# A Mamba-2 layer with a memory and a binary MLP on one core: y laid out with channels on the partitions

## The chip, the cores and the metric

The kernel runs on one core of a Trainium2 chip. The metric is the device time of one execution in microseconds, the median of several runs. The core's engines are TensorE (PE, with its weight loads shown as PEld), VectorE (DVE), ScalarE (ACT), GpSimd (POOL) and SyncE (SP, which issues most DMAs here). Each engine works through its own queue in order. They meet only at semaphores.

## The reference, cut to what matters

The input x is 16 sequences x 256 tokens x 128 features, f32. For each sequence:

```
xn   = rmsnorm(x)
z, xBC, dt = split(xn @ in_w.T)            # 256, 512 and 4 columns
xBC  = silu(causal_conv4(xBC) + conv_b)    # -> xs (4 heads x 64), B (128), C (128)
dt   = softplus(dt + dt_bias);  dA = exp(-exp(A_log) * dt)
h_t  = h_{t-1} * dA_t + (dt_t * xs_t) outer B_t ;   y_t = h_t . C_t
y    = y + D_param * xs
y    = rmsnorm(y * silu(z)) * gnorm_w ;  y = y @ out_w.T          # 128 features
scores = sigmoid(relu(y @ scorer_w1.T) @ scorer_w2.T)
pool = the (at most 50) highest-scored tokens with score > 0.5, as summ_w vectors
y    = y + gate * attention(y @ q_w.T, pool @ k_w.T, pool @ v_w.T)
r    = x + y
```

followed by a three-layer MLP with weights of +1 and -1 (128 doubled, 512, 512, 128), and the residuals. The scan over time is computed as attention within the sequence: two blocks of 128 tokens, scores C.B times a decay exp(cum_t - cum_s), times dt * xs.

## The kernel before, in words

All data of one sequence are two blocks of 128 tokens (j = 0, 1), 256 channels of y (4 heads of 64) and 128 features. The loop runs over b, one sequence a step, sixteen steps; `last_step` is the sixteenth with the tail of the pipeline behind it. The program is software-pipelined by hand: step b does the scan of sequence b, the projections and the convolution of b + 1, the norm of b + 2, output projection and scorer of b - 1, selection of the pool for b - 2, logits for b - 3, retrieval and output for b - 4. What each engine does in a step is an explicit list of calls (`step` in each engine's block), and that list is the order; waits are counts on named semaphores.

TensorE's list in a step is x_by_token, layer3(b-1), gated_T(b-1), norm_T(b+1), retrieve(b-4), dt_proj(b+1), out_proj(b-1), scores, segment 0, layer1, y_T, conv_proj, key_T, segment 1, scorer, layer2, segment 2, gather, z_proj(b+1), cum, logits, layer2, pool_vectors, recur part 0, layer2, recur part 1, attention_T(b-3), recur part 2, scorer_row.

The parts that matter here:

- `recur` (L459 to L473): y of a sequence, tokens on the partitions. The stationary operand is the mixed score matrix of a head, `mix` (128 source tokens x 128 target tokens), the moving one `dtx`, dt * xs (128 tokens x 64 channels of the head). Token block 0 takes one matmul a head, block 1 two, so twelve in all, f32. The result fills PSUM bank 6 (`pY`) as tokens x channels.
- `gated` on VectorE (L1129): ysum = pY + xD, where xD = D_param / 2 * xs was made on GpSimd by `skip_x` (L1381) from the token-major copy `xtok`; then yg = ysum * zg, with zg from z_gate.
- `squares` on ScalarE (L826): two operations with an accumulated sum along the channels, giving `ss` per token; `rms` on GpSimd (L1424): three small operations to rstd.
- `gated_T` (L475) and `gated_T_out` (L832): four TensorE transposes of yg into PSUM, and a ScalarE copy to `ygT`, which `out_proj` (L484) takes as stationary operand. `y_out` (L837) scales the projected rows by rstd.
- `z_proj` (L405): z with tokens on the partitions, six f16 matmuls (a high and a low part of each operand).
- `norm_T`, then ScalarE `xT_high` and VectorE `xT_low`, then `dt_proj`: the normalised input of b + 1, transposed and split into two f16 parts.
- `softplus` on GpSimd (L1385): a chain of some 20 small operations that starts once ScalarE's `exp_dt` is ready. Behind it in GpSimd's queue stand norm, keep_onehot, final, split_cum and base_sum, ending before the next scale_x.
- `conv_silu` (L1100) writes `xbc`, xs, B and C with channels on the partitions, already before this change. x_by_token transposes its xs half for `dtx`.

Of the kernel before, what the change touches and what calls it, by code (L numbers as in the profile page):

```python
# [44 lines left out]
NUMS = {"-1/2": -0.5, "1/2": 0.5, "eps": EPS, "-1": -1.0, "1": 1.0, "2": 2.0, "1/8": 0.125, "1/DI": 1.0 / DI,  # L45
        "rms eps": EPS * (2 * WS) ** 2, **{f"atanh{i}": 2.0 / (2 * i + 1) for i in range(ATANH_TERMS)}}


def layer_kernel(nc, x, norm_w, in_w, conv_w, conv_b, dt_bias, A_log, D_param, gnorm_w, out_w,
# [10 lines left out]
    with ctx:  # L60
# [27 lines left out]
        dpar_bc = sb("dpar_bc", [P, HEADS])  # L88
# [34 lines left out]
        dhalf = sb("dhalf", [P, DI])  # L123
# [32 lines left out]
        xbc = sb("xbc", [P, CB, T])  # L156
        zth = sb("zth", [P, TJ, DI])
        zg = sb("zg", [P, TJ, DI])
        xtok = sb("xtok", [P, TJ, DI])
        dtx = sb("dtx", [P, TJ, DI])  # L160
        xD = sb("xD", [P, TJ, DI])
        decay = sb("decay", [P, 3, HEADS, P])
        mix = sb("mix", [P, 3, HEADS, P])
        ysum = sb("ysum", [P, TJ, DI])
        yg = sb("yg", [P, TJ, DI])
        ysq = sb("ysq", [P, TJ, DI], bf16)
        ss = sb("ss", [P, 2])
        rt = sb("rt", [P, 2])
        rstd = sb("rstd", [P, 2])
        ygT = sb("ygT", [P, TJ, T])  # L170
# [56 lines left out]
        def pR(r):  # L227
# [11 lines left out]
            "decay_ready", "mix_ready", "y_done", "ysum_ready", "yg_ready", "ss_ready",  # L239
            "rstd_step", "rstd_ready", "ygT_done", "ygT_ready", "yo_done", "y_ready", "yT_done",  # L240
# [31 lines left out]
        N_IN, N_W, N_SMALL, N_MLP = 3, 9, 8, 3  # L272
# [71 lines left out]
        def _(pe):  # L344
# [45 lines left out]
            def conv_proj(n, par, half):  # L390
                dst = pB if half else pA
                if half == 0:
                    pe.wait_ge(S["raw_ready"], n + 1)
                elif has(n, -1):
                    pe.wait_ge(S["xtok_ready"], n)
                    if has(n, -2):
                        pe.wait_ge(S["ygT_ready"], n - 1)
# [7 lines left out]
            def z_proj(n, par):  # L405
                pe.wait_ge(S["conv_step"], 12 * n + 6)
                for j in range(TJ):
                    o = pA[:, j * DI:(j + 1) * DI]
                    t = slice(j * P, (j + 1) * P)
# [12 lines left out]
            def x_by_token(b):  # L422
                pe.wait_ge(S["xbc_ready"], 2 * b + 1)
                pe.wait_ge(S["conv_step"], 12 * b + 12)
                for j in range(TJ):
                    for k in range(2):
                        nc.tensor.transpose(pB[:, j * DI + k * P:j * DI + (k + 1) * P], xbc[:, k, j * P:(j + 1) * P],  # L427
                                            ident[:, :]).then_inc(S["xtok_done"], 1)

            def scores(b):  # L430
# [5 lines left out]
                mm(pG[:, 0:T], xbc[:, 2, 0:P], xbc[:, 3, :], start=True, stop=True).then_inc(S["g_done"], 1)  # L436
                mm(pG[:, T:T + P], xbc[:, 2, P:T], xbc[:, 3, P:T], start=True, stop=True).then_inc(S["g_done"], 1)

            def segment(b, k):
# [4 lines left out]
                if k == 0:  # L444
                    pe.wait_ge(S["ysum_ready"], b)
# [12 lines left out]
            def recur(b, parts=(0, 1, 2)):  # L458

                if 0 in parts:  # L460
                    pe.wait_ge(S["mix_ready"], 3 * b + 3)
                    pe.wait_ge(S["x_scaled"], 2 * b + 1)
                    for h in range(HEADS):
                        c = slice(h * HD, (h + 1) * HD)
                        mm(pY[:, c], mix[:, 0, h, :], dtx[:, 0, c], start=True, stop=True)  # L465
                for h in range(HEADS):
                    if 1 + h // 2 in parts:
                        c = slice(h * HD, (h + 1) * HD)
                        o = pY[:, DI + h * HD:DI + (h + 1) * HD]
                        mm(o, mix[:, 1, h, :], dtx[:, 0, c], start=True, stop=False)  # L470
                        last = mm(o, mix[:, 2, h, :], dtx[:, 1, c], start=False, stop=True)  # L471
                if 2 in parts:
                    last.then_inc(S["y_done"], 1)  # L473

            def gated_T(b):  # L475
                pe.wait_ge(S["yg_ready"], b + 1)
                if has(b, 1):
                    pe.wait_ge(S["xtok_ready"], b + 2)
                for k in range(2):
                    for j in range(TJ):  # L480
                        nc.tensor.transpose(pB[:, k * T + j * P:k * T + (j + 1) * P], yg[:, j, k * P:(k + 1) * P],
                                            ident[:, :]).then_inc(S["ygT_done"], 1)

            def out_proj(b):  # L484
                pe.wait_ge(S["ygT_ready"], b + 1)
# [4 lines left out]
                for j in range(TJ):  # L490
                    o = pO[:, j * D:(j + 1) * D]
                    mm(o, ygT[:, 0, j * P:(j + 1) * P], out_wT[:, 0, :], start=True, stop=False)  # L492
                    mm(o, ygT[:, 1, j * P:(j + 1) * P], out_wT[:, 1, :], start=False, stop=True).then_inc(S["yo_done"], 1)
# [79 lines left out]
            def logits(r):  # L573
# [5 lines left out]
                elif r == NB - 2:  # L579
                    pe.wait_ge(S["ygT_ready"], NB)  # L580
# [21 lines left out]
            def retrieve(r):  # L602

                pe.wait_ge(S["atT_ready"], r + 1)
                if r == NB - 4:
                    pe.wait_ge(S["ysum_ready"], NB)
# [76 lines left out]
            def last_step(b, par, half):  # L683

                x_by_token(b)
                gated_T(b - 1)
                layer3(b - 1)
                scores(b)
# [3 lines left out]
                out_proj(b - 1)  # L692
# [13 lines left out]
                gated_T(b)  # L706
                layer2(b, 1, (0,))
# [825 lines left out]
```

## Time and profile before

| | |
|---|---|
| runs | 424.95, 426.28, 427.61 us; median 426.28 |
| profiled execution | 426.15 us, span 424.4 us |
| busy share of the span | PE 89%, PEld 65%, DVE 73%, ACT 60%, POOL 71% |
| mean granted TensorE clock | 0.944 |
| x_by_token of the first and of the last step | 32.5 and 373.3 us |

The span is the time from the first to the last instruction. Busy shares are averages over setup, sixteen steps and tail. Matmul records overlap: a matmul's record is longer than the distance to the next one's start, so the cost of one in a full queue is read from the distance of starts. An f32 matmul is recorded as two (x2), one for each of its two passes. A granted clock of 1.00 is 2.4 GHz, one of 0.50 is 1.2 GHz. "[0.29 <-DVE xT_lo L1071]" means 0.29 us of idle time before the instruction, ended by that instruction on VectorE.

### The profile page before, as it was taken

To read this page: it belongs to the slowest core of one execution; us is meant where nothing else is said; L and a number is where in the kernel's file an instruction comes from. 1 tells how busy PE (TensorE), PEld (TensorE's weight loads), DVE (VectorE), ACT (ScalarE), POOL (GpSimd) and SP (SyncE) were. 2 spreads that over 40 slices of the span, in tenths; PEclk is the share of its full clock that TensorE was granted. 3 is DMA by queue.
4 is the path that set the end of the run, shared out by engine and by line. 5 is a ranking of instruction groups with operands and counts; after the bars stand their busy time and mean duration, and the time that the engine had idled before them with its cause. 6 is when DMAs were issued, how large, how long until landed. Compare 5 with 4: busy or idle time off the path is not lost. (4 is left out here: it accounts for less than half of the span.)

```text
span 424.4 us, 9088 instructions
## 1 busy us (share of the span) xinstructions
PE 376.6 (89%) x2744; PEld 277.6 (65%) x2744; DVE 308.0 (73%) x807; ACT 256.4 (60%) x723; POOL 302.9 (71%) x820
## 2 busy tenths in 40 slices
PE   2278989897999999899999999999999999999895
PEld 1145757576676768686767767676767677767663
DVE  2876858586969787777879696878877786855431
ACT  2234666656757676657676675767675767664531
POOL 5985875746758878787878788887878787744352
PEclk9956989898999999999999999999999999999955
DMA  5100000000000101001000000010000000000000
GB/s 122 48 1 15 1 15 9 8 1 15 2 14 2 28 0 27 2 2 28 2 27 2 27 2 27 2 29 2 14 2 3 14 2 14 2 15 12 3 25 25
DMA packets 14616, 6.24 MB, mean 15 GB/s; under 512 B 4036, under 2 KB 14568, under 8 KB 14568
## 3 DMA queue, kind: packets, MB, share of 16 engines
q1 hardware_dynamic: 12648, 5.64, 4.8%
q8 instruction: 22, 0.36, 0.4%
q10 hardware_dynamic: 1920, 0.02, 0.2%
q14 instruction: 26, 0.21, 0.2%
HBM read 3.36 MB, written 2.10 MB: 13 GB/s over the span
## 5 line engine op out<-in xcount | busy, mean ns | idle before, releaser
L1097 DVE SCALAR_TENSOR_TENSOR acc<-bank,cw,acc 128x253 f32<-128x253 f32 (+2 forms) x192 | 78.4, 471 | 0.6 <-ACT acc L774 0.6
L538 PE MATMUL bank<-h_hi,k 128*128 128x256 f16 x256 | 59.6, 273 | 0.0
L539 PE MATMUL bank<-h_lo,k 128*128 128x256 f16 x256 | 59.4, 273 | 0.0
L1118 DVE SCALAR_TENSOR_TENSOR h_lo<-bank,h_hi 128x512 f16<-128x512 f32 x64 | 44.0, 688 | 19.8 <-ACT h_hi L803 18.6
L1126 DVE TENSOR_TENSOR mix<-decay,bank 128x512 f32<-128x512 f32 x48 | 31.4, 680 | 28.1 <-ACT decay L809 28.1
L809 ACT ACTIVATE decay<-bank 128x512 f32<-128x512 f32 x48 | 29.0, 606 | 24.6 <-PE bank L455 24.6
L803 ACT ACTIVATE h_hi<-bank 128x512 f16<-128x512 f32 x64 | 38.0, 593 | 6.1 <-PE bank L539 5.1
L1377 POOL TENSOR_TENSOR dtx<-xtok,dt 128x512 f32<-128x512 f32 x16 | 17.2, 1075 | 25.7 <-ACT xtok L814 15.5
L538 PEld LDWEIGHTS bank<-h_hi,k 128*128 128x128 f16 x256 | 26.7, 104 | 9.0 <-issue 6.8
L1105 DVE SCALAR_TENSOR_TENSOR xbc<-cth,acc 128x512 f32<-128x512 f32 x32 | 32.2, 1007 | 0.0
L774 ACT ACTIVATE acc<-bank,cb_sb,cw 128x256 f32<-128x256 f32 x64 | 31.1, 577 | 1.2 <-PE bank L403 1.1
L1404 POOL TENSOR_TENSOR sp<-sp 128x8 f32<-128x8 f32 x112 | 24.8, 221 | 8.8
L1403 POOL TENSOR_TENSOR sp<-sp,nums 128x8 f32<-128x8 f32 x112 | 24.6, 220 | 8.8
L539 PEld LDWEIGHTS bank<-h_lo,k 128*128 128x128 f16 x256 | 25.1, 98 | 4.0
L814 ACT ACTIVATE xtok<-bank 128x512 f32<-128x512 f32 x16 | 9.6, 597 | 29.6 <-PE bank L427 29.6
L780 ACT ACTIVATE cth<-acc 128x512 f32<-128x512 f32 x32 | 20.1, 628 | 9.9 <-DVE acc L1097 9.9
L471 PE MATMUL bank<-dtx,mix 128*128 128x64 f32 x128 | 24.7, 275 | 0.0
L470 PE MATMUL bank<-dtx,mix 128*128 128x64 f32 x128 | 24.5, 273 | 0.0
L872 ACT ACTIVATE ex<-bank,mn 128x50 f32<-128x50 f32 x32 | 9.4, 299 | 20.2 <-DVE mn L1174 20.1
L401 PE MATMUL bank<-xT_hi,wt_hi 128*128 128x256 f16 x64 | 18.1, 283 | 3.3 <-DVE raw L1077 3.3
L1132 DVE TENSOR_TENSOR ysum<-bank,xD 128x512 f32<-128x512 f32 x16 | 11.0, 689 | 13.7 <-PE bank L471 13.7
L470 PEld LDWEIGHTS bank<-dtx,mix 128*128 128x128 f32 x128 | 19.3, 191 | 2.4 <-issue 2.2
(234 smaller groups left out, 1197.4 us busy)
## 6 DMA issues: line engine op xcount, KB each, us to landing
xall<-in_L_attn_x SPq DMA_DIRECT2D x16, 128.0 KB, 2.3
out<-obuf SPq DMA_DIRECT2D x16, 128.0 KB, 1.9
seg_r<-parts SPq DMA_DIRECT2D x48, 2.0 KB
inw_ld<-in_L_attn_in_w SPq DMA_DIRECT2D x1, 384.0 KB
k_ld<-in_L_ffn_k SPq DMA_DIRECT2D x1, 256.0 KB, 3.0
seg_l<-parts SPq DMA_DIRECT2D x16, 6.0 KB
outw_ld<-in_L_attn_out_w SPq DMA_DIRECT2D x1, 128.0 KB, 4.3
gatew_ld<-in_L_attn_gate_w SPq DMA_DIRECT2D x1, 128.0 KB, 3.6
```

The lines of the kernel that those rows point to most:

```text
L470: mm(o, mix[:, 1, h, :], dtx[:, 0, c], start=True, stop=False)
L471: last = mm(o, mix[:, 2, h, :], dtx[:, 1, c], start=False, stop=True)
L538: mm(o, k1_16[:, k, m * P:(m + 1) * P], h1_hi[:, k, :], start=k == 0, stop=False)
L539: last = mm(o, k1_16[:, k, m * P:(m + 1) * P], h1_lo[:, k, :], start=False, stop=k == FB - 1)
L774: go(acc[:, c, :], src[:, i * T:(i + 1) * T], ACT.Identity, bias=cb_sb[:, c:c + 1], scale=cw[:, c, TAPS - 1:TAPS]).then_inc(S["acc_ready"], 1)
L803: go(dst[:, 2 * half:2 * half + 2, :], F[half][:, :].rearrange("p (c t) -> p c t", c=2), ACT.Relu).then_inc(S[ready], 1)
L809: go(decay[:, k, :, :], pS(b, k)[:, :].rearrange("p (h t) -> p h t", h=HEADS), ACT.Exp).then_inc(S["decay_ready"], 1)
L1097: v.scalar_tensor_tensor(acc[:, c, late:], src[:, i * T:(i + 1) * T - late], cw[:, c, k:k + 1], acc[:, c, late:], ALU.mult, ALU.add).then_ ...
L1105: v.scalar_tensor_tensor(xbc[:, c, :], cth[:, c, :], 1.0, acc[:, c, :], ALU.add, ALU.mult).then_inc(S["xbc_ready"], 1)
L1118: v.scalar_tensor_tensor(lo[:, c, :], F[half][:, :].rearrange("p (c t) -> p c t", c=2), 0.0, hi[:, c, :], ALU.max, ALU.subtract).then_inc( ...
L1126: v.tensor_tensor(mix[:, k, :, :], decay[:, k, :, :], pG[:, k * P:(k + 1) * P].unsqueeze(1).broadcast_to([P, HEADS, P]), ALU.mult).then_in ...
L1404: link(g.tensor_tensor(sp[:, 7, :], sp[:, 7, :], sp[:, 6 if t else 5, :], ALU.mult))
```

## The change

Everything between the recurrence and the output projection is laid out with channels on the partitions and tokens along the free axis.

- `recur`: `dtx` (128 source tokens x 64 channels) becomes the stationary operand and `mix` the moving one. The head's 64 channels come out on 64 PSUM partitions; heads 0 and 2 take array columns 0 to 63, heads 1 and 3 columns 64 to 127 (`tile_position`). Source block 0 serves both target blocks in one matmul of 256 columns; source block 1 adds one of 128 columns. Eight matmuls, in two parts in place of three; attention_T stands before the second part.
- gated_T, gated_T_out, ygT, skip_x and xD are gone. out_proj takes yg itself, in gated_T's place of the queue.
- z_proj swaps its operands, so that z too has channels on the partitions.
- `gated` makes ysum in two operations, xs * (D_param / 2) + pY, with D_param / 2 as a scalar per partition. xs is kept in two buffers (`xch`), B and C in another (`bc`).
- The sum of squares runs over partitions now: ScalarE squares all in one operation, GpSimd adds the two channel halves (`square_sum`), TensorE multiplies by a column of ones (`sum_squares`, behind retrieve in its queue, ahead of dt_proj), VectorE scales (`mean_square`), GpSimd takes the power.

```diff
             def z_proj(n, par):
...
-                for j in range(TJ):
...
-                    mm(o, xT_hi[:, par, t], wt_hi[:, 0:DI], start=True, stop=False)
-                    mm(o, xT_hi[:, par, t], wt_lo[:, 0:DI], start=False, stop=False)
-                    mm(o, xT_lo[:, par, t], wt_hi[:, 0:DI], start=False, stop=True).then_inc(S["z_done"], 1)
+                for c in range(2):
+                    o = pA[:, c * T:(c + 1) * T]
+                    ch = slice(c * P, (c + 1) * P)
+                    mm(o, wt_hi[:, ch], xT_hi[:, par, :], start=True, stop=False)
+                    mm(o, wt_hi[:, ch], xT_lo[:, par, :], start=False, stop=False)
+                    mm(o, wt_lo[:, ch], xT_hi[:, par, :], start=False, stop=True).then_inc(S["z_done"], 1)
...
+            def recur(b, pairs=(0, 1)):
+                if 0 in pairs:
                     pe.wait_ge(S["mix_ready"], 3 * b + 3)
+                    pe.wait_ge(S["x_scaled"], b + 1)
+                for c in pairs:
+                    for i in range(2):
+                        h = 2 * c + i
+                        mm(pY[i * HD:(i + 1) * HD, c * T:(c + 1) * T], dtx[:, 0, h * HD:(h + 1) * HD], mix[:, 0:2, h, :],
+                           start=True, stop=False, tile_position=(0, i * HD))
+                    for i in range(2):
+                        h = 2 * c + i
+                        last = mm(pY[i * HD:(i + 1) * HD, c * T + P:(c + 1) * T], dtx[:, 1, h * HD:(h + 1) * HD], mix[:, 2, h, :],
+                                  start=False, stop=True, tile_position=(0, i * HD))
+                if 1 in pairs:
                     last.then_inc(S["y_done"], 1)
 
+            def sum_squares(b):
+                pe.wait_ge(S["sqs_ready"], b + 1)
                 if has(b, 1):
                     pe.wait_ge(S["xtok_ready"], b + 2)
+                for j in range(TJ):
+                    mm(pB[:, j:j + 1], sqs[:, j * P:(j + 1) * P], ones32[:, 0:1], start=True, stop=True).then_inc(S["ss_done"], 1)
 
             def out_proj(b):
-                pe.wait_ge(S["ygT_ready"], b + 1)
+                pe.wait_ge(S["yg_ready"], b + 1)
...
                 x_by_token(b)
                 if has(b, -1):
                     layer3(b - 1)
-                    gated_T(b - 1)
+                    out_proj(b - 1)
                 norm_T(b + 1)
                 if has(b, -BLEND):
                     retrieve(b - BLEND)
+                if has(b, -1):
+                    sum_squares(b - 1)
                 dt_proj(b + 1, 1 - par)
-                if has(b, -1):
-                    out_proj(b - 1)
                 scores(b)
...
                 layer2(b, 1, (1,))
-                recur(b, (1,))
                 if has(b, -ATTEND):
                     attention_T(b - ATTEND)
-                recur(b, (2,))
+                recur(b, (1,))
...
             def squares(b):
                 act.wait_ge(S["yg_ready"], b + 1)
...
+                go(ysq[:, :, :], yg[:, :, :], ACT.Square).then_inc(S["sq_ready"], 1)
...
             def gated(b):
                 dve.wait_ge(S["y_done"], b + 1)
...
+                for c in range(2):
+                    v.scalar_tensor_tensor(ysum[:, c, :], xch[:, b % 2, c, :], dhalf[:, c:c + 1], pY[:, c * T:(c + 1) * T],
+                                           ALU.mult, ALU.add).then_inc(S["ysum_ready"], 1)
...
+            def mean_square(b):
+                dve.wait_ge(S["ss_done"], 2 * b + 2)
+                dve.wait_ge(S["rstd_ready"], b)
+                v.tensor_scalar(rt[:, :], pB[:, 0:TJ], 1.0 / DI, EPS * (2 * WS) ** 2, ALU.mult, ALU.add).then_inc(S["rt_ready"], 1)
...
                 if has(b, 2):
                     stats(b + 2, par, half + 1)
+                if has(b, -1):
+                    mean_square(b - 1)
                 dt_raw(b + 1)
...
+            def square_sum(b):
+                pool.wait_ge(S["sq_ready"], b + 1)
+                pool.wait_ge(S["ss_done"], 2 * b)
+                g.tensor_tensor(sqs[:, :], ysq[:, 0, :], ysq[:, 1, :], ALU.add).then_inc(S["sqs_ready"], 1)
 
             def rms(b):
...
+                pool.wait_ge(S["rt_ready"], b + 1)
                 pool.wait_ge(S["y_ready"], 2 * b)
                 g.tensor_tensor(rstd[:, :], rt[:, :], num("-1/2", P, TJ), ALU.pow).then_inc(S["rstd_ready"], 1)
...
                 scale_x(b)
                 if has(b, -1):
+                    square_sum(b - 1)
                     rms(b - 1)
-                skip_x(b)
                 softplus(b + 1)
```

In `last_step` out_proj(b - 1) moves to the front, ahead of layer3(b - 1), which sum_squares(b - 1) follows; out_proj(b) takes gated_T(b)'s place, and sum_squares(b) follows layer2(b, 1, (0,)). D_param is loaded by two small DMAs in place of one, to the two halves of the partitions.

## Rows read from the trace of the kernel before

**Rows 1.** Windows: busy us (instructions) of PE, PEld, DVE, ACT, POOL; clock; DMA

```profile
77.00:80.00 3.00, 3.00 (x12) 2.31 (x11) 0.82 (x6) 0.83 (x3) 1.69 (x9) 0.50 0.02 5
200.00:225.00 25.00, 23.97 (x186) 17.69 (x184) 20.42 (x57) 17.07 (x49) 20.25 (x57) 1.00 0.04 12
```

**Rows 2.** Timeline of VectorE: start us, duration us, instruction

```profile
211.56 0.69 DVE L1132 TENSOR_TENSOR ysum<-bank,xD 128x512 f32<-128x512 f32 x1 [1.12 <-PE bank L471]
212.29 1.11 DVE L1137 TENSOR_TENSOR yg<-ysum,zg 128x512 f32<-128x512 f32 x1
...
231.40 0.59 DVE L1183 TENSOR_TENSOR at<-ex,rec 128x100 f32<-128x100 f32 x1
...
372.77 0.69 DVE L1132 TENSOR_TENSOR ysum<-bank,xD 128x512 f32<-128x512 f32 x1 [1.12 <-PE bank L471]
```

**Rows 3.** Waits of TensorE, 190 to 375 us: us in total, times, longest

```profile
PE bank L410 <- DVE acc L1097: 4.4, 8, 0.6
PE bank L386 <- DVE xT_lo L1071: 2.9, 8, 0.5
```

**Rows 4.** Timeline of TensorE, end of a step: attention_T, the recurrence's end, scorer_row

```profile
209.85 0.64 PE L599 MATMUL bank<-ident,at 128*50 128x128 f32 x4
...
210.91 0.39 PE L470 MATMUL bank<-dtx,mix 128*128 128x64 f32 x2
211.14 0.39 PE L471 MATMUL bank<-dtx,mix 128*128 128x64 f32 x2
211.46 0.69 PE L511 MATMUL bank<-hsc,sw_bc 32*128 32x256 f32 x2
```

**Rows 5.** Timeline of TensorE, next step, from gated_T to scores

```profile
213.51 0.63 PE L481 MATMUL bank<-ident,yg 128*128 128x128 f32 x4
214.34 0.41 PE L378 MATMUL bank<-ident,xn 128*128 128x128 f32 x2 [0.20 <-DVE zg L1110]
214.68 1.13 PE L616 MATMUL bank<-vv_all,atT 50*128 50x256 f32 x4
...
216.74 0.16 PE L386 MATMUL bank<-wt_hi,xT_hi 128*128 128x4 f16 x1 [0.29 <-DVE xT_lo L1071]
...
216.89 0.47 PE L492 MATMUL bank<-out_wT,ygT 128*128 128x128 f32 x2
...
217.86 0.60 PE L436 MATMUL bank<-xbc 128*128 128x256 f32 x2
218.30 0.38 PE L437 MATMUL bank<-xbc 128*128 128x128 f32 x2
```

**Rows 6.** Timeline of TensorE, last step: gated_T followed by ready work

```profile
390.50 0.60 PE L481 MATMUL bank<-ident,yg 128*128 128x128 f32 x4
390.94 0.27 PE L538 MATMUL bank<-h_hi,k 128*128 128x256 f16 x1
```

**Rows 7.** Groups of VectorE: xcount, busy us, mean ns, idle before

```profile
L1097 DVE SCALAR_TENSOR_TENSOR acc<-bank,cw,acc 128x253 f32<-128x253 f32 x64 | 27.5, 470 | 0.6 <-ACT acc L774 0.6
```

**Rows 8.** Timeline of ScalarE: y_out and decay_exp

```profile
218.06 0.63 ACT L841 ACTIVATE yall<-bank,rstd 128x128 f32<-128x128 f32 x2 [0.30 <-PE bank L493]
219.36 0.60 ACT L809 ACTIVATE decay<-bank 128x512 f32<-128x512 f32 x1 [0.67 <-PE bank L455]
```

**Rows 9.** Timeline of GpSimd: dtx, xD, start of softplus, end of base_sum

```profile
213.50 1.04 POOL L1377 TENSOR_TENSOR dtx<-xtok,dt 128x512 f32<-128x512 f32 x1 [0.65 <-issue]
...
216.17 1.27 POOL L1383 TENSOR_TENSOR xD<-xtok,dhalf 128x512 f32<-128x512 f32 x1
217.85 0.20 POOL L1397 TENSOR_TENSOR sp<-sp,nums 128x8 f32<-128x8 f32 x1 [0.41 <-ACT sp L765]
...
234.95 0.73 POOL L1447 TENSOR_TENSOR base<-base,yall 128x256 f32<-128x256 f32 x1
```

**Rows 10.** Timeline of TensorE, step 2: dt_proj without the retrieval ahead

```profile
76.35 0.16 PE L386 MATMUL bank<-wt_hi,xT_hi 128*128 128x4 f16 x1 [1.99 <-DVE xT_lo L1071]
```

**Rows 11.** The page's groups: the recurrence's weight loads

```profile
L470 PEld LDWEIGHTS bank<-dtx,mix 128*128 128x128 f32 x128 | 19.3, 191 | 2.4 <-issue 2.2
```

More of the change, by code:

```diff
@@ L155, in layer_kernel @@
         cth = sb("cth", [P, CB, T])
-        xbc = sb("xbc", [P, CB, T])
-        zth = sb("zth", [P, TJ, DI])
-        zg = sb("zg", [P, TJ, DI])
+        xch = sb("xch", [P, 2, 2, T])
+        bc = sb("bc", [P, 2, T])
+        zth = sb("zth", [P, 2, T])
+        zg = sb("zg", [P, 2, T])
         xtok = sb("xtok", [P, TJ, DI])
         dtx = sb("dtx", [P, TJ, DI])
-        xD = sb("xD", [P, TJ, DI])
         decay = sb("decay", [P, 3, HEADS, P])
         mix = sb("mix", [P, 3, HEADS, P])
[L164 to L167, printed above, removed]
+        ysum = sb("ysum", [P, 2, T])
+        yg = sb("yg", [P, 2, T])
+        ysq = sb("ysq", [P, 2, T])
+        sqs = sb("sqs", [P, T])
         rt = sb("rt", [P, 2])
         rstd = sb("rstd", [P, 2])
-        ygT = sb("ygT", [P, TJ, T])
         hsc = sb("hsc", [HID, T])
@@ L685, in last_step @@
                 x_by_token(b)
-                gated_T(b - 1)
+                out_proj(b - 1)
                 layer3(b - 1)
+                sum_squares(b - 1)
                 scores(b)
@@ L705, in last_step @@
                 layer2(b, 0, (1,))
-                gated_T(b)
+                out_proj(b)
                 layer2(b, 1, (0,))
+                sum_squares(b)
                 scorer_row(b - 1)
-                out_proj(b)
                 layer2(b, 1, (1,))
@@ L748, in _ @@
             w(cb_sb[:, :], conv_b.rearrange("(a p) -> p a", p=P))
-            w(dpar_bc[:, :], D_param.partition_broadcast(P))
+            for i in range(2):
+                w(dpar[i * HD:(i + 1) * HD, :], D_param.rearrange("(c i) -> i c", i=2)[i:i + 1, :].squeeze(0).partition_broadcast(HD))
             def xT_high(n, par):
@@ L827, in squares @@
                 act.wait_ge(S["yg_ready"], b + 1)
-                act.wait_ge(S["rstd_step"], 2 * b)
-                for j in range(TJ):
-                    go(ysq[:, j, :], yg[:, j, :], ACT.Square, accum_out=ss[:, j:j + 1]).then_inc(S["ss_ready"], 1)
-            def gated_T_out(b):
-                act.wait_ge(S["ygT_done"], 4 * b + 4)
-                act.wait_ge(S["yo_done"], 2 * b)
-                go(ygT[:, :, :], pB[:, :].rearrange("p (k t) -> p k t", k=2), ACT.Copy).then_inc(S["ygT_ready"], 1)
+                act.wait_ge(S["sqs_ready"], b)
+                go(ysq[:, :, :], yg[:, :, :], ACT.Square).then_inc(S["sq_ready"], 1)
             def y_out(b):
@@ L1102, in conv_silu @@
                 dve.wait_ge(S["cth_ready"], 2 * n + half + 1)
-                dve.wait_ge(S[("xtok_done", "g_done")[half]], (4, 2)[half] * n)
+                if half:
+                    dve.wait_ge(S["g_done"], 2 * n)
+                    dst = bc[:, :, :]
+                else:
+                    if has(n, -2):
+                        dve.wait_ge(S["xtok_done"], 4 * (n - 1))
+                    dst = xch[:, n % 2, :, :]
                 c = slice(2 * half, 2 * half + 2)
-                v.scalar_tensor_tensor(xbc[:, c, :], cth[:, c, :], 1.0, acc[:, c, :], ALU.add, ALU.mult).then_inc(S["xbc_ready"], 1)
+                v.scalar_tensor_tensor(dst, cth[:, c, :], 1.0, acc[:, c, :], ALU.add, ALU.mult).then_inc(S["xbc_ready"], 1)
             def z_gate(n):
@@ L1267, in last_step @@
                 keys(b - 2)
+                mean_square(b - 1)
                 mixing(b, 0)
@@ L1279, in last_step @@
                 hidden_low(b, 1, 0)
+                mean_square(b)
                 keys(b - 1)
```

84 lines of the change are left out of this document (24 added, 60 removed).

## The prediction

> **What bounds the kernel now.** I read the engine windows first, to see who is busy where, then TensorE's waits, then the timelines of one step. In a full step TensorE is busy 23.97 of 25 us at a granted clock of 1.00; VectorE and GpSimd reach 20.4 and 20.3 [rows 1]. The addition of ysum starts at 211.56 and, seven steps on, at 372.77 [rows 2]: a period of 23.03 us. TensorE waits three times in a step, each time for VectorE. Two waits come every time [rows 3]: z_proj for the first half of the convolution (4.4 us over 8 steps, 0.55 each), dt_proj for xT_lo (2.9, 0.36 each). The third is small: norm_T for zg (0.20 in the step shown [rows 5]). So time goes where TensorE's queue gets shorter, as long as no other engine's loop is longer than the queue.
>
> The idle times are counted from modelled ends and hide some of each wait. Four transposes of y take 0.44 us when the next matmul is ready (390.50 to 390.94 [rows 6]), but 0.83 before norm_T (213.51 to 214.34 [rows 5]): that wait is really 0.39, twice what the view says. I add about 0.15 to each wait.
>
> **The change, for a full step (b = 4 to 14, eleven of them).**
>
> Recurrence. Before: twelve f32 matmuls of 64 columns, 0.22 each (210.91 to 211.14 is 0.23 [rows 4]), 2.65 us. After: four of 256 columns and four of 128. A 256-column f32 matmul takes 0.44 (217.86 to 218.30 [rows 5]), so a 128-column one 0.22: 4 x 0.44 + 4 x 0.22 = 2.64. If one head must end before the next begins, the new layout saves nothing; if the two positions always ran side by side it would take 1.32. No row shows two positions at once, so 0 and -1.32 are the ends. Every f32 matmul here is two passes, and TensorE starts in order: a head's second pass may cover the other head's first, not its own. Stacked that way a pair of heads takes about 0.75 to 0.8, two pairs 1.6. I take -1.05, nearer the full end because the two share no columns of the array and no PSUM partitions.
> The Trainium skill says the same ("TensorEngine Tiling (Array Packing)", Key Properties: different tiles can load and multiply in parallel, and a change of tile alone does not drain). By it the term is between -1.0 and -1.3. No row here shows it.
>
> Array shape. A matmul with another shape of stationary operand than its predecessor starts 0.1 late: 211.14 to 211.46 is 0.32, against 0.23 between equals [rows 4]. Attention_T (50 stationary columns) now stands between layer2 and the 64-column recurrence instead of inside the latter: one change of shape fewer, -0.1, if 50 and 64 count as one shape.
>
> gated_T out, sum_squares in. Four transposes, 0.44 [rows 6], against two matmuls of one column: four passes, each at best as long as its load. A pass with a full f32 operand comes every 0.11 us [rows 4], so 0.44: 0.
>
> z_proj has the same six 256-column f16 matmuls: 0. Out_proj keeps its 0.9 us; it moves ahead of norm_T.
>
> dt_proj's wait. Out_proj (216.89 to 217.86 [rows 5]) no longer stands behind it, and sum_squares (0.44) stands between norm_T and dt_proj; ScalarE drops the 0.6 us copy ygT ahead of xT_hi. xT_lo is then in time: -0.5 (0.36 + 0.15). In a step without the cover the wait would be as before, 0.
>
> norm_T's wait for zg is covered by out_proj: -0.25 on average. In its place out_proj waits for yg. VectorE's sum was one operation, 211.56 to 212.29, 0.73 with its gap; now two with a pointer scalar, of 0.47 like the convolution's taps [rows 7], about 0.9 together. yg ended at 213.40 (212.29 + 1.11) and gated_T began at 213.51, so there is no slack: +0.15.
>
> Attention_T moves ahead of recur's second half, 0.9 us, and the first half is 0.2 shorter. It begins at 209.85 [rows 4], one period later 232.88; at is ready at 231.99 [rows 2]. 0.9 of slack against 1.1 moved: +0.2. Queued behind that wait: recur, y_done, gated.
>
> y_out. It now needs sum_squares, mean_square (VectorE, 0.2) and the power on GpSimd, and stands ahead of decay_exp on ScalarE, whose idle time there is 0.67, behind a y_out of 0.63 [rows 8]. It starts some 0.8 later against the scores: +0.1. mean_square stands in VectorE's queue ahead of dt_raw, which waits for a later matmul anyway: 0, at most +0.2. z_proj's wait for the convolution stays.
>
> GpSimd loses xD (1.27) and two small operations, and gains a 256-column sum (0.73, like base) [rows 9]. Its softplus now stands behind the reduction. Its loop: dtx starts at 0, sqs ready at 1.85, sum_squares 0.44, then dt_proj to softplus 1.1 as before (216.74 to 217.85 [rows 5, 9]) and 0.1 for mean_square: 3.5. From softplus to the end of base is 17.83 (217.85 to 234.95 + 0.73) [rows 9]. 3.5 + 17.83 + 0.1 = 21.4 us. In the step shown sqs would be there at 213.50 + 1.85 = 215.35, and TensorE at sum_squares at 213.51 + 0.15 (yg) + 0.9 (out_proj) + 0.34 (norm_T) + 1.6 (retrieve, 214.68 to 216.74 less the wait) = 216.5 [rows 5, 9]: 1.1 us of slack.
>
> Sum: -1.05 - 0.1 - 0.5 - 0.25 + 0.15 + 0.2 + 0.1 = **-1.45**, a period of 21.6, just above GpSimd's 21.4. A full overlap would be stopped there: -1.6 at most.
>
> **Elsewhere.** Eleven full steps: -16.0. Step 0 to 3: -1.15 each for recurrence and shape, -4.6. Steps 1 to 3 have no retrieval to cover xT_lo: the wait is 1.99 [rows 10]; out_proj and sum_squares take a part of it, which leaves about 1.0, less 0.35 for yg and at: 3 x -0.65 = -2.0. After that wait the granted clock is at 0.50 (1.2 GHz) for 77 to 80 us [rows 1]. If the shorter waits leave it at 2.4 GHz, out_proj, scores and segment run at full rate, some 1.6 us a step, up to -5; I take 0, since a low-duty stretch stays. Last step: the recurrence's gain is mostly lost, since yg(15) waits for VectorE's selection; -0.5. Setup: one more small DMA, two memsets fewer, behind the weights' arrival: 0. Total -23.1. The profiled execution took 426.15 us (span 424.4), 0.13 under the median of 426.28: **403 us**.
>
> **The rivals.**
> 1. The positions do not overlap in f32 (0.28). For: no row shows two at once, and the arithmetic of streamed columns is equal. The waits still go: -1.45 + 1.05 = -0.4; 11 x -0.4 - 0.4 - 2.0 = -6.8, and 0 to -5 from the clock: 419 to 414, say **418**.
> 2. Slower: a change of position costs what a change of shape does (0.14). Place: between neighbouring matmuls of the recurrence, eight changes a step. Price 0.1 each: -0.4 + 0.8 = +0.4, over 15 steps +6: **432**. From 0.05 a change it eats the rest, from 0.09 the kernel is 1% slower. For: 0.32 against 0.23 [rows 4]. Against: there the shape changes too.
> Part of this chance is another rule. Loads of 191 ns [rows 11] lie under passes 0.11 apart [rows 4] though all use the same array rows, so loads do overlap today. If they ceased to between positions, 16 passes of 0.19 would add 3 us a step: 465. The Trainium skill would have it so ("TensorE: Matmul & The Clock Gate", Part 3: a load overlaps running matmuls only when the row group differs); the rows speak against it and I leave it 0.02 of the 0.14.
> 3. The square sum comes late (0.06). sum_squares stands in TensorE's queue ahead of dt_proj, scores and everything after, and waits for ScalarE's squares and GpSimd's dtx and sum. It decides once the sum is 1.1 + 1.45 = 2.55 us later than worked out above. At 3.15 us: +0.6 x 15 = +9, **435**. Against: GpSimd idles 0.65 before dtx [rows 9], and loses 1.6 us ahead of softplus.
>
> **Numbers.** Forecast 0.52. The range reaches from the clock's gain on top of full overlap (397) to rival 1's upper end (420) and leaves out rivals 2 and 3. What a measurement can tell is about 1%, 422 to 430.5. Faster: 0.52 + 0.27 of rival 1 = 0.79. Same: the last 0.01 of rival 1 and the half of rival 2 in which a change costs under 0.09, 0.07: 0.08. Slower: the other half and rival 3, 0.13. The likeliest case alone: 397 to 408.
>
> **What would show it.** Recurrence: starts of its matmuls less than 0.44 apart, y_done 0.5 us earlier within each pair. dt_proj without a wait in full steps, out_proj and attention_T with one for yg and at. Waits of sum_squares for sqs under 0.2 us. A granted clock of 1.00 in 50 to 75 us would show the extra gain. Wrong if 128-column accumulations stand 0.22 apart from the other head (rival 1), if gaps of 0.1 stand between equal shapes (rival 2), or if the period stays above 22.5 with z_proj's wait grown: then VectorE, not TensorE, was the loop.

## The result, and the profile after

The changed kernel takes **408.71 us** (median of four runs, 407.03 to 409.57). The kernel before took 425.62 us in the same session (422.73 to 427.61). The ratio is 0.9603 [0.9538, 0.9669]. I had forecast 403 us with a range of 397 to 420: the direction held and the time lies in the range, 5.7 us above the forecast.

Which of my terms failed only shows once the time is cut into stretches. The mark is the same in both kernels: the start of ysum on VectorE, where a step's recurrence has ended. In the profiled execution of after (408.46 us, span 406.7) it stands at 130.74 for step 4, 352.77 for step 14 and 368.78 for step 15; before had 142.11, 372.77 [rows 2] and 388.25.

| stretch | before, us | after, us | gained | forecast |
|---|---|---|---|---|
| start to ysum of step 4 | 142.11 | 130.74 | 11.4 | 8.1 |
| ten full steps, ysum 4 to 14 | 230.66 | 222.03 | 8.6 | 14.5 |
| ysum of step 14 to the end of the span | 51.63 | 53.93 | -2.3 | 0.5 |
| span | 424.4 | 406.7 | 17.7 | 23.1 |

(The forecast for the first stretch is 4.6 + 2.0 for steps 0 to 3 and 1.45 for step 4.) A full step gained 0.86 us, not 1.45. The early steps gained more than I had allowed, and the last step lost.

The engine windows of after come first. Columns as in [rows 1].

```profile
77.00:80.00 3.00, 3.00 (x23) 1.80 (x22) 2.81 (x10) 2.99 (x8) 2.29 (x10) 1.00 0.02 5
181.00:184.00 3.00, 2.67 (x16) 1.89 (x18) 1.53 (x9) 0.83 (x3) 1.53 (x6) 0.62 0.17 42
200.00:225.00 25.00, 23.93 (x191) 17.64 (x189) 21.48 (x57) 17.60 (x50) 19.86 (x50) 1.00 0.05 14
369.00:372.00 3.00, 3.00 (x15) 1.96 (x14) 1.34 (x3) 1.46 (x4) 0.12 (x1) 0.57 0.00 0
```

In 77 to 80 us the granted clock is now 1.00 where it was 0.50 [rows 1]: that is the gain of the early steps that I took as 0 (in 50 to 75 us, where I had named it as a sign, it is 1.00 against 0.93). But dips have appeared among the full steps (0.62 in 181 to 184) and in the last one; before, the full steps ran at 1.00.

TensorE's timeline, one recurrence of after (lines 464 and 468), columns: start, duration, instruction.

```profile
216.15 0.42 PE L567 MATMUL bank<-wvv,sT 128*50 128x256 f32 x1
216.17 0.43 PE L464 MATMUL bank<-mix,dtx 128*64 128x256 f32 x1
216.43 0.57 PE L464 MATMUL bank<-mix,dtx 128*64 128x256 f32 x2
216.65 0.41 PE L468 MATMUL bank<-mix,dtx 128*64 128x128 f32 x2
216.84 0.38 PE L464 MATMUL bank<-mix,dtx 128*64 128x256 f32 x1
217.06 0.38 PE L468 MATMUL bank<-mix,dtx 128*64 128x128 f32 x2
217.37 0.28 PE L534 MATMUL bank<-h_hi,k 128*128 128x256 f16 x1
```

A head starts at 216.17, 0.02 us behind a pass of pool_vectors (L567, 50 stationary columns) that stands ahead of it in the queue, and beside it. Then the passes of the two heads run side by side. How long a pair of heads takes is plainest in the last step, where two pairs follow each other with nothing else between or beside them:

```profile
364.30 0.65 PE L464 MATMUL bank<-mix,dtx 128*64 128x256 f32 x4
364.79 0.39 PE L468 MATMUL bank<-mix,dtx 128*64 128x128 f32 x4
365.00 0.60 PE L464 MATMUL bank<-mix,dtx 128*64 128x256 f32 x4
```

The first pair's four long passes, 0.22 us each where they follow one another, fit into 0.49 us here, and the whole pair is 364.30 to 365.00, 0.70 us. I had said 0.75 to 0.8, and 1.32 without overlap.

The four largest waits of TensorE, 190 to 375 us of after: us in total, times, longest.

```profile
PE bank L408 <- DVE acc L1083: 4.4, 8, 0.6
PE bank L478 <- POOL sqs L1425: 2.8, 5, 0.6
PE bank L561 <- DVE onehot L1167: 1.7, 1, 1.7
PE bank L488 <- DVE yg L1130: 1.1, 4, 0.5
```

z_proj's wait is what it was [rows 3] and dt_proj's is gone. New is sum_squares' wait for GpSimd's sqs: five times in eight steps. And in the last step gather waits 1.7 us for onehot.

This is GpSimd's timeline around that wait, then TensorE's for the same time.

```profile
221.30 1.30 POOL L1442 TENSOR_SCALAR base<-xall,norms 128x128 f32<-128x128 f32 x2
222.69 1.16 POOL L1446 TENSOR_TENSOR base<-base,yall 128x256 f32<-128x256 f32 x1
223.81 1.04 POOL L1379 TENSOR_TENSOR dtx<-xtok,dt 128x512 f32<-128x512 f32 x1
224.81 0.72 POOL L1425 TENSOR_TENSOR sqs<-ysq 128x256 f32<-128x256 f32 x1
226.46 0.70 POOL L1430 TENSOR_TENSOR rstd<-rt,nums 128x2 f32<-128x2 f32 x1 [0.94 <-DVE rt L1135]
```

```profile
224.28 0.71 PE L614 MATMUL bank<-gate1T,yTall 128*128 128x128 f32 x4
225.58 0.61 PE L478 MATMUL bank<-ones,sqs 128*128 128x1 f32 x4 [0.59 <-POOL sqs L1425]
```

GpSimd goes from base straight into dtx, and from dtx into sqs, with no idle time noted; sqs is ready at 225.53 and TensorE starts 0.05 later. So the reduction waits for GpSimd, and GpSimd is late because its previous step's work has only just ended. That is a loop: the reduction lets GpSimd start its softplus, the softplus and all that stands behind it end in base_sum, and only then come dtx and the next square sum.

### The profile page after: what moved, and what is told of

Its sections match the earlier page's. It is cut to its first block, busy times and chain, and to the rows that moved or that the text cites. A ratio compares the mean times of both kernels' runs of the same rounds, so it can differ in the third digit from the quotient of the medians.

```text
span 406.7 us, 8749 instructions
## 1 busy us (share of the span) xinstructions
PE 355.7 (87%) x2600; PEld 253.4 (62%) x2616; DVE 304.3 (75%) x839; ACT 242.6 (60%) x659; POOL 290.5 (71%) x786
## 4 chain that ended last, share of the span: by engine, by line
POOL 27%; PE 26%; DVE 23%; issue 13%; ACT 9%; DMA 1%; POOLq 0%; DVEq 0%; ACTq 0%
DVE acc L1083 7%; ACT h_hi L799 3%; DVE h_lo L1110 3%; PE bank L612 3%; POOL sp L1402 2%; POOL sp L1401 2%; PE bank L614 2%; POOL base L1442 2%; DVE yg L1130 2%; POOL dtx L1379 2%; POOL fin L1458 2%; PE bank L478 2%; DVE ysum L1124 1%; DVE mix L1118 1%; DVE beats L1156 1%
## 5 line engine op out<-in xcount | busy, mean ns | idle before, releaser
L534 PE MATMUL bank<-h_hi,k 128*128 128x256 f16 x256 | 60.5, 276 | 0.0
L464 PE MATMUL bank<-mix,dtx 128*64 128x256 f32 x128 | 27.9, 394 | 0.0
L1430 POOL TENSOR_TENSOR rstd<-rt,nums 128x2 f32<-128x2 f32 x16 | 11.2, 701 | 20.3 <-DVE rt L1135 20.3
L862 ACT ACTIVATE ex<-bank,mn 128x50 f32<-128x50 f32 x32 | 9.4, 298 | 21.1 <-DVE mn L1172 21.1
L522 PE MATMUL bank<-xT_hi,k 128*128 128x256 f16 x64 | 18.3, 314 | 3.2 <-issue 2.1
L1425 POOL TENSOR_TENSOR sqs<-ysq 128x256 f32<-128x256 f32 x16 | 15.7, 980 | 6.6 <-ACT ysq L825 6.6
L612 PE MATMUL bank<-vv_all,atT 50*128 50x256 f32 x64 | 19.9, 435 | 0.5 <-ACT atT L869 0.5
```

The costliest lines, as they stand in the source:

```text
L464: mm(pY[i * HD:(i + 1) * HD, c * T:(c + 1) * T], dtx[:, 0, h * HD:(h + 1) * HD], mix[:, 0:2, h, :], start=True, stop=False, tile_position= ...
L534: mm(o, k1_16[:, k, m * P:(m + 1) * P], h1_hi[:, k, :], start=k == 0, stop=False)
L612: mm(pR(r)[:, j * 2 * D:(j + 1) * 2 * D], atT[:, r % 2, j * P:(j + 1) * P], vv_all[:, r, :], start=j == 0, stop=False)
```

## The experiments

The first question was whether the loop through GpSimd takes what full steps should have gained. I took the whole GpSimd sum out, first with the data types unchanged. TensorE sums both halves itself (this kernel is called the f32 halves below, and the next one the f16 halves or the f16 kernel):

```
-  mm(pB[:, j:j+1], sqs[:, j*P:(j+1)*P], ones32[:, 0:1], start=True, stop=True)
+  mm(pB[:, j:j+1], ysq[:, 0, j*P:(j+1)*P], ones32[:, 0:1], start=True, stop=False)
+  mm(pB[:, j:j+1], ysq[:, 1, j*P:(j+1)*P], ones32[:, 0:1], start=False, stop=True)
   ...
-  square_sum(b - 1)      # GpSimd's queue
```

> The changed kernel without GpSimd's addition of the two channel halves: TensorE sums both halves itself, four f32 matmuls of one column in place of two (0.44 us more). Theory (GpSimd's lateness at sum_squares and the clock drop behind it cost the full steps 1 us each over TensorE's own 21.2): no wait there, period 21.6, 408.7 - 10 x 0.6 = 403. Rival (the waits cost nothing that matters): +0.44 in 15 steps, 415.

Measured: 404.19 us (402.52 to 405.06), ratio 0.9528 [0.947, 0.9586]. Full steps take 21.50 us on average, nine of the ten between 21.43 and 21.54. No wait for GpSimd is left, and the granted clock is 1.00 from 125 to 350 us (0.97 in after). TensorE does 0.4 us more work in a step and the step is 0.7 us shorter, so the wait and the dips came from the GpSimd sum. The theory had 403 and a period of 21.6.

Then the same with ysq and the ones in f16 (yg scaled by 1/128 ahead of the square, undone in mean_square):

```
-  ysq = sb("ysq", [P, 2, T])
+  ysq = sb("ysq", [P, 2, T], f16)
   ...
-  go(ysq[:, :, :], yg[:, :, :], ACT.Square)
+  go(ysq[:, :, :], yg[:, :, :], ACT.Square, scale=1.0 / (2 * WS))
```

> As the one that sums both halves on TensorE, but the squares are kept in f16 (scaled by 1/128 before squaring), so that the four one-column matmuls have f16 loads and cost about 0.1 to 0.2 in place of 0.44. Theory: no wait at sum_squares, no drop of the clock behind it, period 21.0, 408.7 - 11 x 1.1 - 1 = 396. Rival (waits cost nothing that matters): 405 to 409.

Measured: **393.05 us** (391.59 to 394.51), ratio 0.9259 [0.9201, 0.9317], with full steps of 20.79; the theory had 396 and 21.0. TensorE's timeline of this kernel:

```profile
219.67 0.17 PE L478 MATMUL bank<-ones,ysq 128*128 128x1 f16 x1
219.70 0.16 PE L479 MATMUL bank<-ones,ysq 128*128 128x1 f16 x1
...
219.77 0.16 PE L384 MATMUL bank<-wt_hi,xT_hi 128*128 128x4 f16 x1
```

The reduction now takes 0.10 us in place of the 0.44 that I counted, and a step is 0.71 shorter than with f32.

The other direction: one more GpSimd operation of the same size ahead of square_sum.

```
 def square_sum(b):
+    ...
+    g.tensor_tensor(idle[:, :], xall[:, 0, ...], xall[:, 1, ...], ALU.add)   # 128x256 f32
     pool.wait_ge(S["sq_ready"], b + 1)
```

> The changed kernel with one more GpSimd addition of 128 x 256 f32 in each step, ahead of the sum of squares; its result is not used. Theory (GpSimd's loop from dtx over sqs, sum_squares, mean_square, rstd, softplus to base_sum sets the period of the full steps, in turn with TensorE): +0.75 us in each of ten or eleven full steps, so 408.7 + 8 = 417, with a wait for sqs in every step. Rival (TensorE and VectorE set the period, the wait for sqs is only an accident of single steps): 409 to 410.

Measured: 419.57 us (ten runs, 415.42 to 422.41), ratio 0.9851 [0.9815, 0.9887]. Full steps take 22.97. The wait in 125 to 350 us:

```profile
PE bank L479 <- POOL sqs L1428: 8.3, 7, 1.3
```

It was 3.5 us in 6 waits in after, in the same window, and the granted clock there fell from 0.97 to 0.94. The added operation took 0.72 to 1.19 us and costs 0.77 us per full step, in part as waiting and in part through the lower clock behind the waits; the run doesn't separate the two. The theory had 417 with a wait in every step; from 125 to 350 us there are seven, of up to 1.3 us. The rival that took the wait for sqs for an accident of single steps (409 to 410) is out.

The second question was what the overlap of the two positions is worth. I first reordered the heads so that the two matmuls of one head follow each other:

```
 for i in range(2):
     ...
     mm(pY[i*HD:(i+1)*HD, c*T:(c+1)*T], ..., tile_position=(0, i*HD))
-for i in range(2):
-    ...
     last = mm(pY[i*HD:(i+1)*HD, c*T+P:(c+1)*T], ..., tile_position=(0, i*HD))
```

> The changed kernel with the two matmuls of one head next to each other (256 columns, 128 columns, then the other head), so that the two tile positions can only overlap at the seam. Both theories: a pair takes about 1.1 us in place of 0.64. Theory (GpSimd's loop of 21.9 us limits the full steps): TensorE's own loop grows from 21.2 to 22.2, the waits for sqs and the drops of the clock behind them go, so the full steps stay near the 22.2 they average now; steps 0 to 4 and the last one pay 1.0 each: 412 to 414. Rival (TensorE sets every step): +1.0 in each of 16 steps, 424 to 425. If positions do not overlap at all: no change, 409.

Measured: 408.84 us (407.41 to 410.67), ratio 0.9633 [0.9576, 0.969], no different from after. That is the time I had expected if positions do not overlap at all, but the timeline says why it is not that: as a way to stop the overlap the edit failed.

```profile
217.41 0.65 PE L464 MATMUL bank<-mix,dtx 128*64 128x256 f32 x4
217.84 0.44 PE L466 MATMUL bank<-mix,dtx 128*64 128x128 f32 x4
218.21 0.28 PE L532 MATMUL bank<-h_hi,k 128*128 128x256 f16 x1
...
365.23 0.66 PE L464 MATMUL bank<-mix,dtx 128*64 128x256 f32 x4
365.71 0.39 PE L466 MATMUL bank<-mix,dtx 128*64 128x128 f32 x4
365.93 0.65 PE L464 MATMUL bank<-mix,dtx 128*64 128x256 f32 x4
```

The queue now holds a head's first matmul and its accumulation, then the other head's two. The trace still shows the four passes of L464 first and then the four of L466, and the pair takes 0.80 us with a change of shape behind it, and 0.70 in the last step (365.23 to 365.93), where the next pair follows: what it took in the order of after. The Trainium skill says of the engine that its matmuls start and end strictly in the order of the queue, and that a load overlaps running matmuls only where the row group differs ("TensorE: Matmul & The Clock Gate", Part 3). This run shows otherwise for the starts at two column positions on the same rows: the second head's long passes, third in the queue, start before the first head's short ones, as if each position kept an order of its own.

To really stop it, the recurrence has to use all columns. Here the 128 dtx columns of both heads are the stationary operand, so the second head's output takes the place of the first's.

```
-mm(pY[i*HD:(i+1)*HD, c*T:(c+1)*T], dtx[:, 0, h*HD:(h+1)*HD], mix[:, 0:2, h, :],
-   start=True, stop=False, tile_position=(0, i*HD))
+mm(pY[:, c*T:(c+1)*T], dtx[:, 0, c*P:(c+1)*P], mix[:, 0:2, h, :], start=True, stop=False)
```

> The changed kernel with the recurrence on the whole array: each matmul takes the 128 channels of both heads of a pair as stationary operand, so no two can run side by side; the second head's result overwrites the first's, so half of y is wrong. Columns streamed per head are the same. Both theories: a pair takes 1.3 us in place of 0.65, TensorE's loop grows by 1.3 to 1.4 a step. Theory (GpSimd and the clock behind its wait hold the full steps at 22.2 now): full steps 22.6, +4 over ten; the early steps pay in full, +6: 418 to 420. Rival (TensorE sets every step): +1.35 x 16 = 430. If the tile positions do nothing: 409.

Measured: 414.33 us (411.96 to 416.66), ratio 0.9718 [0.9655, 0.9781]. Full steps: 22.31, no wait for sqs, granted clock 1.00 from 125 to 350 us. So in the changed kernel the overlap is worth only 0.1 us per full step (22.31 against 22.20). In the profiled executions (412.16 against 408.46 us) 3.1 of the 3.7 us lie before step 4 (ysum at 133.79 against 130.74). Two of this kernel's four runs took 412, two 416.5; what the slower two add no trace shows. The theory had 418 to 420, with full steps of 22.6. The same edit on the kernel with f16 squares:

> The kernel with f16 squares summed on TensorE (393 us), with the recurrence on the whole array (second head overwrites the first, half of y wrong). Here nothing waits for GpSimd, so the overlap should be worth its whole price: +1.35 x 16 = 393 + 22 = 415. Rival (the overlap is worth only what it showed in the changed kernel, about 10): 403.

Measured: 408.01 us (407.08 to 409.08), ratio 0.9578 [0.9537, 0.962], full steps of 22.05 against 20.79. There the overlap is worth **1.26 us a step and 15 us in all**, between the 22 of the theory and the 10 of the rival. TensorE's timeline:

```profile
217.40 0.70 PE L464 MATMUL bank<-mix,dtx 128*128 128x256 f32 x2
217.94 0.38 PE L466 MATMUL bank<-mix,dtx 128*128 128x128 f32 x2
218.16 0.60 PE L464 MATMUL bank<-mix,dtx 128*128 128x256 f32 x2
218.59 0.38 PE L466 MATMUL bank<-mix,dtx 128*128 128x128 f32 x2
218.81 0.27 PE L533 MATMUL bank<-h_hi,k 128*128 128x256 f16 x1
```

A pair is 217.40 to 218.81, 1.41 us. Of it 0.1 goes with the change of shape ahead of it (its first matmul takes 0.54, its third 0.43), so 1.31 where two positions took 0.70.

The third question was the order of the queue. With everything else as in after, out_proj goes back behind dt_proj, as before:

```
 layer3(b - 1)
-out_proj(b - 1)
 norm_T(b + 1)
 ...
 dt_proj(b + 1, 1 - par)
+out_proj(b - 1)
```

> The changed kernel with out_proj back behind dt_proj. Theory (the place of out_proj took away the waits before dt_proj and norm_T, and with the long one of steps 1 to 3 the drop of the clock; and TensorE now reaches sum_squares 0.9 us earlier, while the sum comes no earlier): waits of 1 us or more for sqs in nearly every step, clock drops in steps 1 to 3 and after many waits: 417 to 424. Rival (only the order of equal work changes, the wait is elsewhere): 409 to 411.

Measured: 418.44 us (417.18 to 418.75), ratio 0.9809 [0.9775, 0.9842]. It is 9.7 us slower than after; ysum of step 4 stands 7.5 us later (138.27), while a full step takes 22.28, no more than in after. The windows of this kernel, and its waits from 125 to 370 us:

```profile
50.00:75.00 25.00, 20.77 (x153) 14.38 (x151) 17.59 (x40) 13.62 (x33) 14.53 (x41) 0.86 0.03 7
75.00:100.00 25.00, 20.72 (x156) 14.73 (x156) 19.42 (x54) 16.12 (x43) 14.90 (x42) 0.93 0.04 12
```

```profile
PE bank L408 <- DVE acc L1084: 6.4, 11, 0.9
PE bank L376 <- DVE zg L1103: 5.2, 10, 0.7
PE bank L478 <- POOL sqs L1426: 2.8, 10, 0.4
```

norm_T's wait for zg is back, 0.52 us a time and up to 1.9 in the early steps, and the granted clock in the early steps is 0.86 and 0.93 where after has 1.00. The time lies in the theory's 417 to 424, but half of the theory failed: it had waits of 1 us or more for sqs, and from 125 to 370 us they are 0.4 at most. Nor is there a wait for xT_lo in the full steps: what took dt_proj's wait away there is not out_proj's place. The same edit on the f16 kernel, where GpSimd doesn't blur the full steps:

> The kernel with f16 squares summed on TensorE (393 us), with out_proj back behind dt_proj. Theory: dt_proj waits 0.5 us a step for xT_lo again, norm_T 0.25 for zg, +0.6 x 11, and steps 1 to 3 have their 2 us wait and their clock drop back, +5 to +8: 404 to 407. Rival (order is worth nothing once GpSimd is out of the loop): 393 to 395.

Measured: 405.12 us (404.51 to 405.29), ratio 0.95 [0.947, 0.9529], within the theory's 404 to 407, though again with no wait for xT_lo in the full steps. Its ysum of step 4 is at 140.08 against 131.54, and a full step takes 21.23 against 20.79. So out_proj's place is worth 12 us there: in the profiled runs 8.5 by ysum of step 4 and 4.4 in ten full steps; the stretch behind step 14 gives 2.1 of them back (51.19 against 53.34).

That last stretch has something of its own to say. The late-out_proj kernel has the same list in its last step, and TensorE waits as long at its gather (L562), but no low clock follows. Its timeline, and its window 369 to 372 us:

```profile
366.24 0.65 PE L562 MATMUL bank<-onehot,yall 128*128 128x50 f32 x4 [1.74 <-DVE onehot L1169]
```

```profile
369.00:372.00 3.00, 3.00 (x30) 2.77 (x28) 0.91 (x3) 1.46 (x4) 0.00 (x0) 1.00 0.00 0
```

The f16 kernel with out_proj early has a clock of 0.74 in 354.5 to 360 us behind that wait, and 2.1 us more. So it is the lower clock behind the wait, far more than the wait, that costs the end of the kernel its time.

Last, the last step. Its recurrence ends at about 365.7 in after, and gather, next in the queue, waits:

```profile
367.55 0.65 PE L561 MATMUL bank<-onehot,yall 128*128 128x50 f32 x4 [1.72 <-DVE onehot L1167]
368.03 0.27 PE L534 MATMUL bank<-h_hi,k 128*128 128x256 f16 x1
...
370.80 0.40 PE L534 MATMUL bank<-h_hi,k 128*128 128x256 f16 x1
```

The f16 matmul of 0.27 us takes 0.40 three microseconds later, and the granted clock in 369 to 372 us is 0.57: in these 3 us it is mostly at its lower level. I moved ready work into the wait:

```
 recur(b)
-gather(b - 2)
 layer2(b, 0, (0,))
+layer2(b, 0, (1,))
+gather(b - 2)
 pool_vectors(b - 2)
 attention_T(b - 3)
-layer2(b, 0, (1,))
```

> The changed kernel; in the last step alone layer2(b, 0, ...) (sixteen 256-column f16 matmuls, 1.76 us) stands ahead of gather(b - 2) instead of around pool_vectors and attention_T. Theory: the last step lost what the recurrence gained, because TensorE came to gather before VectorE's onehot (1.72 us of waiting at 367.55) and the granted clock then fell to 0.57 for 369 to 372 us. With ready work in the wait the clock should stay at 1.00 there and out_proj(b) should start when yg is there, at about 370.4 instead of 372.5: 2.1 us less, 406.5. Rival: the last step is bound by VectorE's and ScalarE's chain behind onehot (softmax, ysum, yg, squares), whatever TensorE does: under 0.5 us less, 408.4.

> The kernel with f16 squares summed wholly by TensorE (393.05 us), with the same move in its last step. Its granted clock is 0.74 in 354.5 to 360 us of the profile, behind the same wait. Theory: 2.1 us less, 391.0. Rival: under 0.5 us less, 392.8.

Measured: on the changed kernel 409.67 us (406.06 to 412.63, six runs), ratio 0.9577 [0.9523, 0.963], which is no difference from after that these runs can tell; the theory had 406.5. Three of the runs took 406 to 407.5 and three about 412. In the profiled run, one of the longer (412.03 us), the second step took 22.45 us against 20.17 and the clock was low from 359 to 371 us, before the ysum of the last step (372.40), neither of which the move touches. On the f16 kernel 391.93 us (390.47 to 392.77), ratio 0.9192 [0.9161, 0.9223], 1.1 us less, where the theory had 2.1 (391.0); the intervals of the two ratios overlap. It is the fastest version that I have. The f16 kernel with the move, TensorE's timeline:

```profile
352.14 0.27 PE L536 MATMUL bank<-h_lo,k 128*128 128x256 f16 x1
352.28 0.65 PE L562 MATMUL bank<-onehot,yall 128*128 128x50 f32 x4
353.26 0.42 PE L567 MATMUL bank<-sT,wmT 128*128 128x50 f32 x2 [0.33 <-ACT sT L850]
```

The wait for onehot is gone and the granted clock in 352 to 358 us is 1.00. From ysum of step 14 to the h_lo on which layer3 waits (359.90 on VectorE) it takes 21.42 us against 23.58 without the move: the 2.1 expected. But the clock then reaches its lower level three matmul groups earlier in the closing work, and to the end of the span only 1.4 of it is left (51.92 against 53.34). Why it falls earlier there these runs don't show.

## Why the prediction was right, and which step was off

**Overlap: right.** TensorE's queue was the bound before, and two positions do run side by side. The term was -1.05 between 0 and -1.32; two pairs at 0.70 against 2.65 us before make -1.25, and taking the overlap away costs 1.26 a step. The gaps that I had put between stacked passes aren't there. Rival 1 (no overlap, 418) is refuted by the timeline and by the whole-array run, rival 2 (a change of position costs) by a pair in 0.70 us with no gap in it. What the Trainium skill says of different tiles ("TensorEngine Tiling (Array Packing)", Key Properties: they load and multiply in parallel, and a change of tile doesn't drain) this trace bears out for two positions of 64 columns, with a pair in 0.70 us.

**Waits: right, but for sqs.** In the full steps dt_proj's is gone and norm_T's comes back as soon as out_proj does. Out_proj and attention_T have the small ones that I gave them, or smaller: yg 0.8 us in 4 waits and at 0.3 in 2 from 125 to 350 us of after, and at 0.17 each where TensorE runs freely (1.2 us in 7 waits, 190 to 360 us of the f32 halves).

**The step that failed is GpSimd's loop.** The forecast put it at 21.4 us, just under TensorE's 21.6, and gave sum_squares 1.1 us of slack. Measured from sum_squares at 203.77 to the next one at 225.58, where GpSimd was the last to arrive, it is 21.81. The parts: from sum_squares to the start of softplus (205.23 on GpSimd) 1.46, where I had 1.64; from there to the end of base (223.85) 18.62, where I had 17.83; from there to sqs ready (225.53) 1.68, where I had 1.95. So the term that was too small is the one from softplus to base, by 0.8, and it is base_sum that grew. Its two parts last 2.55 us here (221.30 to 223.85) and lasted 1.68 before, 234.00 to the end of 234.95 + 0.73 [rows 9]. The first of these rows is of before, the others are of after, from a step in which TensorE did not wait for sqs:

```profile
234.00 0.87 POOL L1443 TENSOR_SCALAR base<-xall,norms 128x128 f32<-128x128 f32 x2
```

```profile
198.57 0.87 POOL L1442 TENSOR_SCALAR base<-xall,norms 128x128 f32<-128x128 f32 x2
199.52 0.73 POOL L1446 TENSOR_TENSOR base<-base,yall 128x256 f32<-128x256 f32 x1
...
201.67 1.17 POOL L1425 TENSOR_TENSOR sqs<-ysq 128x256 f32<-128x256 f32 x1
```

It is so throughout: before each of the six waits for sqs from 125 to 350 us the two parts of base took 1.30 and 1.16 and the square sum its forecast 0.72; in the four steps without a wait they took 0.87 and 0.73, and the square sum 1.17. What stretches the addition is VectorE, as the last section shows. I had taken both durations from rows in which nothing stretched them. No run here moves base_sum away from VectorE's operations, so this split of the loop rests on the rows alone; that the loop is what holds the full steps is shown by the f32 halves, the f16 halves and the added operation.

The loop's 21.81 is 0.2 more than the 21.6 I gave TensorE, and TensorE itself was faster than that. The f32 run without the GpSimd sum shows by how much: 21.50 with 0.44 more reduction work than I had counted for after, so about 21.1 for TensorE alone, 2.0 under 23.07. My sum of TensorE's terms (-1.45) was thus too small, by 0.2 for the recurrence and 0.3 that no run assigns to one term. It didn't matter to the time: the loop of GpSimd, which I had as a stop at 21.4, decided, and it stood 0.4 higher. After's 22.20 lies 1.1 above that 21.1. 0.7 of it is the loop; 0.4 goes with steps of 23.4 us, four of the ten, in which a low clock follows the wait, each followed by one of 21.2 (21.0 the last): a mean of 22.3, where the two steps with the wait but no low clock take 21.9. Rival 3 had the right place, but I let it decide only from 2.55 us of lateness on; and the price of the clock behind a 0.6 us wait was in none of my cases.

**Early steps: direction right, size off.** Forecast 8.1, measured 11.4. The text named a granted clock of 1.00 in 50 to 75 us as the sign of an extra gain of up to 5 and took 0. It came, 3.3 over the forecast. The late out_proj shows where it comes from: with norm_T's waits of up to 1.9 us back the clock is at 0.86 and 0.93, and ysum of step 4 is 7.5 us later, waits and clock together.

**Last step: wrong sign.** I said that the recurrence's gain would be mostly lost to yg. TensorE came to gather before onehot, and the clock fell behind that wait: -2.3 in place of +0.5. On the f16 kernel the same wait without a low clock leaves a last stretch of 51.19 us, 0.4 under that of before (51.63), which is close to the +0.5; with the low clock it is 53.34. So the clock is the price there. On the changed kernel the spread of the runs hides what the move gives.

Sum: 11.4 + 8.6 - 2.3 = 17.7 against 23.1. That the forecast came as near as it did is in part luck: the full steps gave 5.9 us less and the end 2.8 less, and the early steps 3.3 more than I had added up.

## What to carry to other kernels

When one engine's queue gets shorter, work out the loop of the next one before adding the gains up: it bounds them. A GpSimd operation can take half as long again, depending on what VectorE does beside it, so a slack of a few tenths is none. A reduction that TensorE waits for belongs on the engine that is ahead; in 16 bits four one-column matmuls cost 0.1 us and made the 1.3 us overlap pay in full. Price a new wait with and without the lower clock that may follow it, and put ready work where an engine has become early.

## What the runs showed of the hardware

- **GpSimd and VectorE meet at more than semaphores: they block each other.** base_sum's addition takes 0.73 us alone and 1.16 at 222.69, when this VectorE operation with two inputs in SBUF had begun 0.11 earlier:

```profile
222.58 0.68 DVE L1097 SCALAR_TENSOR_TENSOR bc<-cth,acc 128x512 f32<-128x512 f32 x1
```

  It ends at 223.26 by the record, and the addition 0.59 later. The other way round, yg on VectorE takes 1.19 where its shortest takes 0.69, beside a base that had begun 0.09 earlier (199.52, shown above); it ends 0.55 after base:

```profile
199.61 1.19 DVE L1130 TENSOR_TENSOR yg<-ysum,zg 128x512 f32<-128x512 f32 x1
```

  The Trainium skill has this rule ("SBUF — State Buffer", SBUF: two separate sides): whichever of the two, a VectorE operation with two inputs in SBUF or a GpSimd one that reads SBUF, starts first holds their shared ports for the whole instruction, and the other waits. Both pairs of rows agree with it within 0.15 us.
- **Two column positions behave like two queues.** Their matmuls overlap in both orders of issue tried (0.70 us for a pair in either), and one of them also starts beside an earlier matmul of 50 columns (216.17). That last overlap gains little: from pool_vectors' last matmul to layer2 it is 216.15 to 217.37, 1.22 us, and 1.27 with the heads in turn.
- **In f32 a one-column matmul costs nearly what one of 64 columns does.** It is two passes of about 0.1 us each (eight passes in 222.32 to 223.13 of the f32 halves), where a 64-column one takes 0.23 [rows 4]. In f16 it takes 0.025 us; a step with four f16 ones is 0.71 us shorter than with four f32 ones.
- **The same wait is followed by a lower clock at one time and not at another.** Of the six waits for sqs from 125 to 350 us of after, 0.59 us each, those at 136.31, 180.94, 269.39 and 314.02 have a low clock behind them (0.72 over the 6 us from the wait on), those at 225.58 and 247.48 have 1.00 there. The 1.7 us wait for onehot has 0.57 behind it in after and 1.00 in the f16 kernel with the late out_proj. z_proj's wait for the convolution, 0.5 us in every step, had none behind it: before, the f32 and f16 halves and both whole-array kernels have it and show 1.00 from 125 to 350 us. What tells them apart no run here shows.
